# Weight loads beside planned pieces instead of in runs of one per piece

## The diff under test

A function `load_plan` replaces the runs. For every part of a weight it finds the first and the last piece that uses it. A part may go out from the last use of its own memory, and no longer only after the whole buffer's last tile. From there, loads are spread evenly, at most 3 pieces apart, to be out 6 pieces (AHEAD) before the first use; where that can't be met, they go out at once. The small `lB` load now goes with part 4 of `wfs`, not part 0. The first two F tiles of each group but the last are placed one step later in ORDER.

```diff
-        lead = 1 if last else (3 * p) // 7 + f % 2
+        lead = (1 if last else (3 * p) // 7 + f % 2) - (p == 0 and not last)
...
+def load_plan(items):
+    pieces = [(it[1], it[2]) for it in items if it[0] == "P"]
+    first, last = {}, {}
+    for p, (tile, k) in enumerate(pieces):
+        if tile[0] == "F":
+            parts = [("F", tile[1], 4 * k + q) for q in range(4)]
+        else:
+            parts = [("R", ring_no(tile), k)]
+        for part in parts:
+            first.setdefault(part, p)
+            last[part] = p
+    free, plan, at = {}, {}, -9.0
+    for part in first:
+        old = (part[0], part[1] - (1 if part[0] == "F" else 2), part[2])
+        if old in last:
+            free.setdefault(last[old], []).append(part)
+    ready = []
+    for p in range(len(pieces)):
+        ready = sorted(ready + free.get(p, []), key=lambda part: (first[part], part[2]))
+        room = [(first[part] - AHEAD - p) / (n + 1.0) for n, part in enumerate(ready)]
+        while ready and (p - at >= min(room + [3.0]) or first[ready[0]] <= p + AHEAD):
+            plan.setdefault(p, []).append(ready.pop(0))
+            at = p
+            room = [(first[part] - AHEAD - p) / (n + 1.0) for n, part in enumerate(ready)]
+    return plan
...
-                if k == 0:
+                if k == 4:
                     E.dma_start(lB[:, :], lBi[i, :, :]).then_inc(sem["lb_in"], 16)
...
-                    if base_next:
-                        E.wait_ge(sem["pj_mm"], done)
-                        load_base(*base_next.pop(0))
-                    if ring_next:
-                        E.wait_ge(sem["pj_mm"], done)
-                        load_ring(*ring_next.pop(0))
+                    for kind, n, k in PLAN.get(done - 1, []):
+                        E.wait_ge(sem["pj_mm"], 64 + done)
+                        if kind == "F":
+                            load_base(n, k)
+                        else:
+                            i, r = (n + 2) // 4, (n + 2) % 4
+                            load_ring(n, (i, 8 + i, 16 + i, 24 + i)[r], k)
```

More of the change, by code:

```diff
@@ L27 @@
 LAST_LAG = 4.0
+AHEAD = 6
 NF = NH * 16
@@ L263, in count_order, with ring_no @@
     return ends, bank, prev, holder[:2]
+def ring_no(tile):
+    kind, i = tile[0], tile[1]
+    if i == 0:
+        return {"K": 0, "V": 1}[kind]
+    return {"K": 4 * i - 2, "V": 4 * i - 1, "Q": 4 * i + (tile[3] if kind == "Q" else 0)}[kind]
+def load_plan(items):
[23 more added lines that the diff above has]
+    return plan
 def build_program():
@@ L284, in build_program @@
     ENDS, BANK, PREV, LEFT = count_order(ORDER)
+    PLAN = load_plan(ORDER)
     with ExitStack() as stack:
@@ L347, in build_program @@
             sem[n] = en(nc.semaphore(n))
[L349 to L354, removed]
         def ring_chunks(k):
@@ L802, in gpsimd_program @@
                 load_base(0, k)
-            ring_next, base_next, done = [], [], 64
+            done = 0
             for it in ORDER:
                 if it[0] == "P":
-                    tile, k = it[1], it[2]
-                    i = tile[1]
-                    while tile[0] == "F" and base_next and base_next[0][1] < 4 * k + 4:
-                        load_base(*base_next.pop(0))
-                    while tile[0] != "F" and ring_next and ring_next[0][0] == ring_no(tile) and ring_next[0][2] <= k:
-                        load_ring(*ring_next.pop(0))
-                    done += 1
-                    nxt = {("K", i, 1): (4 * i, 16 + i), ("V", i, 1): (4 * i + 1, 24 + i),
-                           ("Q", i, 1, 0): (4 * i + 2, i + 1), ("Q", i, 1, 1): (4 * i + 3, 9 + i)}.get(tile)
-                    if k == 3 and nxt is not None and nxt[0] <= 4 * (NH - 1) + 1:
-                        E.wait_ge(sem["pj_mm"], done)
-                        ring_next += [(nxt[0], nxt[1], q) for q in range(4)]
-                    if tile[0] == "F" and base_no(i, tile[2]) % 16 == 15 and k == 1 and i < NH - 1:
-                        E.wait_ge(sem["pj_mm"], done)
-                        base_next += [(i + 1, q) for q in range(8)]
-                    if base_next:
-                        E.wait_ge(sem["pj_mm"], done)
-                        load_base(*base_next.pop(0))
-                    if ring_next:
-                        E.wait_ge(sem["pj_mm"], done)
-                        load_ring(*ring_next.pop(0))
+                    done += 1
+                    for kind, n, k in PLAN.get(done - 1, []):
[5 more added lines that the diff above has]
+                            load_ring(n, (i, 8 + i, 16 + i, 24 + i)[r], k)
                 elif it[0] == "O" and step_of(it[1])[2] == 1:
```

## The computation

```python
xn = _layernorm(x, axis=-1)                       # x: 4 x 2048 x 4096
# attention: 32 query heads, 16 key/value heads, head size 128, causal
q = (xn @ Wq.T + bq); k = (xn @ Wk.T + bk); v = (xn @ Wv.T + bv)
w = softmax(where(causal, (q k^T) * SCALE, -inf))
s = w @ v
# gate: a dense layer plus a low-rank part chosen by a router
base = einsum('bsd,od->bso', xn, base_W)
logits = einsum('bsd,ed->bse', xn, router_W)      # top 2 of 8
inc = low-rank part of the two chosen experts
g = silu(base + inc * 2)
return x + s * g
```

## Baseline

| what | value |
|---|---|
| median of three runs | 1830.54 us |
| profiled execution: time, span of the slowest core | 1828.96 us, 1827.4 us |
| spans of the 8 cores | 1810.8 to 1827.4 us |
| busy PE / DVE / ACT / POOL | 92% / 40% / 31% / 14% |
| chain that ended last: PE / DMA / DVE | 69% / 15% / 6% |
| one K, V or Q piece in that chain, at full clock | 1.73 us |
| time from issue to landing of a `pp<-pp` transpose | 2.3 / 4.0 / 13.4 us (least, median, most) |
| the same for a part of `wr`, of `wfs` | at most 15.5 us, at most 17.0 us |

### Its profile

The page is one execution under the profiler, slowest core; times in us unless marked ns, Lnnn a source line. Parts: engine busy times, 40 slices in busy tenths (PEclk is TensorE's granted clock), DMA queues, the critical chain, the costliest instruction groups (busy, mean ns, idle before and its releaser), DMA issues.

```text
span 1827.4 us, 35227 instructions; the slowest of 8 cores (1810.8 to 1827.4 us)
## 1 busy us (share of the span) xinstructions
PE 1687.2 (92%) x11496; PEld 1025.4 (56%) x11696; DVE 722.5 (40%) x1655; ACT 559.6 (31%) x1072; POOL 262.5 (14%) x345
## 2 busy tenths in 40 slices
PE   2799999999999999989999899999999899998886
PEld 0244456756656566646656466655666466654565
DVE  0655324443433334333433333333333343333455
ACT  3444023333322233222332223322323232323333
POOL 3000201121111111120211211120201211121001
PEclk9999999999999999999999999999999999999998
DMA  9990548796776766694774966685857957677447
GB/s 154 170 169 4 73 66 117 103 134 83 99 91 92 102 96 91 90 134 70 109 88 71 122 90 98 87 113 85 105 79 94 124 82 104 92 91 108 77 82 105
DMA packets 429917, 180.23 MB, mean 99 GB/s; under 512 B 316464, under 2 KB 424112, under 8 KB 425392
## 3 DMA queue, kind: packets, MB, share of 16 engines
q0 software_dynamic: 116688, 85.55, 37.0%
q1 hardware_dynamic: 308960, 75.63, 28.9%
q10 hardware_dynamic: 4096, 16.79, 3.9%
HBM read 154.35 MB, written 33.55 MB: 103 GB/s over the span
## 4 chain that ended last, share of the span: by engine, by line
PE 69%; DMA 15%; DVE 6%; issue 5%; ACT 2%; SPq 2%; ACTq 0%; DVEq 0%; POOL 0%; POOLq 0%
PE pj L402 37%; PE pj L414 19%; DMA pp<-pp 14%; PE Ob L531 5%; PE S L519 5%; DVE negm L620 2%; ACT pp L741 2%; DMA xn<-xb 2%; SPq L863 1%; PE S L453 1%; DVE xn L560 1%; DVE xn L562 1%; PE pj L420 1%; DVE S L618 1%; DVE gt L648 0%
## 5 line engine op out<-in xcount | busy, mean ns | idle before, releaser
L402 PE MATMUL pj<-xn,wr 128*128 128x512 bf16 x3706 | 874.8, 385 | 22.9 <-DVE xn L562 15.5
L402 PEld LDWEIGHTS pj<-xn,wr 128*128 128x128 bf16 x3840 | 372.7, 99 | 443.4 <-issue 54.3
L741 ACT ACTIVATE pp<-S,negm 128x1024 bf16<-128x1024 f32 (+2 forms) x378 | 323.9, 858 | 653.0 <-DVE negm L624 422.1
L414 PE MATMUL pj<-wfs,xn 128*128 128x256 bf16 x4096 | 476.6, 274 | 0.9 <-DVE gt L630 0.7
L414 PEld LDWEIGHTS pj<-wfs,xn 128*128 128x128 bf16 x4096 | 399.2, 98 | 67.4 <-issue 1.8
L620 DVE TENSOR_REDUCE negm<-S 128x1 f32<-128x1024 f32 (+2 forms) x378 | 343.3, 908 | 217.4 <-PE S L519 188.5
L835 POOL DMA_DIRECT2D out<-gt x128 | 110.5, 863 | 1081.8 <-DVE gt L648 1077.5
L648 DVE SCALAR_TENSOR_TENSOR gt<-Ob,rcp,gt 128x128 f32<-128x128 f32 x256 | 89.8, 351 | 382.7 <-PE Ob L531 354.8
L531 PE MATMUL Ob<-vt,pp 128*128 128x128 bf16 x2176 | 168.9, 220 | 65.5 <-DMA pp<-pp 55.1
L531 PEld LDWEIGHTS Ob<-vt,pp 128*128 128x128 bf16 x2176 | 141.3, 98 | 118.8 <-issue 82.2
L519 PE MATMUL S<-kT,qT 128*128 128x512 bf16 (+3 forms) x577 | 151.2, 347 | 12.8 <-ACT pp L741 6.8
(11 more groups left out here) (77 smaller groups left out, 439.0 us busy)
## 6 DMA issues: line engine op xcount, KB each, us to landing
wr<-wkqv POOLq DMA_DIRECT2D x120, 256.0 KB, 7.2
xn<-xb POOLq DMA_DIRECT2D x16, 1024.0 KB, 71.5
out<-xsel ACTq DMA_DIRECT2D x128, 128.0 KB, 2.8
wfs<-wf POOLq DMA_DIRECT2D x64, 256.0 KB, 9.7
out<-gt POOLq DMA_DIRECT2D x128, 128.0 KB, 4.0
pp<-pp SPq DMA_TRANSPOSE x384, 4.0
wfs<-wkqv POOLq DMA_DIRECT2D x2, 1024.0 KB, 67.8
kT<-wkqv POOLq DMA_DIRECT2D x1, 512.0 KB, 73.4
```

The lines of the kernel that those rows point to most:

```text
L402: m = nc.tensor.matmul(dst[:, :], w[:, 128 * ch:128 * ch + 128], xn[:, ts, ch, :], start=(k == 0 and no == 0), stop=(k == 3 and no == 7))
L414: m = nc.tensor.matmul(dst, xn[:, tb // 4, ch, 128 * (tb % 4):128 * (tb % 4) + 128], wfs[:, 256 * ch:256 * ch + 256], start=(ch == 0), sto ...
L741: nc.scalar.activation(probs(n, k0, k1), scores(n)[:, 0:k1 - k0], AF.Exp, bias=negm[:, top:top + 1], scale=1.0, accum_out=rsum[:, c + h:c ...
```

## Expected

From the second head group on, TensorE was taken to set the time, waiting for transposes of the probabilities behind runs of weight parts. Waits 23 us plus clock 8 us minus late weights 7 us gave net 24 us: 1806 us, between 1782 and 1828.

## Measured

The edit saved 2.4% of the run time.

The kernel after takes 1786.88 us (median) against 1830.6 us: the ratio is 0.9763, 95% interval 0.9744 to 0.9782, so 43.7 us less. In some executions of every kernel here four of the eight cores, sometimes all, show a lower granted clock and the time is longer (one of the four of the kernel after took 1994.37 us); the ratios and intervals leave these out. The profiled execution took 1786.79 us. The spans of the eight cores lay between 1810.8 and 1827.4 us before and lie between 1772.0 and 1785.2 us after.

The account below looks back on a forecast made before the run.

Parts of the forecast that it names:

- runs of weight parts fill the DMA engines: Windows where GpSimd issues a run of weight parts: DMA share 0.98 to 1.39, against 0.41 in a quiet 20 us window.
- a transpose behind them needs 7 to 13 us instead of 4: Transposes of the probabilities behind a run of weight parts: 7 to 13 us instead of 4.0, so an output matmul stands still.
- some 43 of the 55.1 us: TensorE's waits for transposes from the second head group on: some 43 us left after about 12 us out of reach.
- a little over half of them, 23 us: TensorE's waits for transposes within reach, some 43 us: a little over half, 23 us, counted on as gain.
- the gate's eight parts would stay fairly dense: Gate weight loads: their memory comes free only at a group's end, so only a little over half the waits go.
- about 12 us lay out of reach: Of the 55.1 us of waits, about 12 us fall after the last weight load or outside its reach.
- the cost of the half clock: Windows like those with runs, once per group: about 0.09 of 40 us, 3.6 us, or 25 us over seven groups.
- the third: Share of the 25 us clock cost, beyond the waits, that should come back: a third, 8 us.
- the price on the other side: Weights that now land late once per group: 1 us each, 7 us set against the gain.
- The prediction's way to a slower kernel: Parts six pieces ahead land after first use, 5 us new waits per group: 1850 us; slower by over 0.2%: chance 0.09.

## Looking back

### Why the prediction was right on the cause and short on the size

**The main cause.** The gain comes from the spacing of the weight loads. Sent in runs, four and more 256 KB parts were in flight for 119 us per core, and 42 of the 384 DMA transposes of the probabilities took over 8 us; sent apart, these are 4 us and 9 transposes. TensorE's wait for transposes fell from 51.8 to 25.2 us in the mean, and from 55.1 to 29.6 us on core 4, which had been the slowest. With the parts of the same plan sent together in fours, with the order and the bytes kept, the time was that of the kernel before (ratio 1.0013, interval 0.997 to 1.0056). With the plan alone, without the move of the gate tiles, it was 1790.7 and 1794.9 us in two runs, and with that move alone 0.9973 of the kernel before (0.9938 to 1.0008).

**Right: what bounds the kernel, and what would act on it.** The prediction said that runs of weight parts fill the DMA engines, that a transpose behind them needs 7 to 13 us instead of 4, and that an output matmul stands still. Transposes issued with no load in flight took 3.6 us in the mean in the kernel before, with one 6.0, with two 6.7, with three 7.8 and with four or more 10.1 us. Size does not explain it: those of 1024 columns alone took 4.1 us with none and 10.5 us with four or more. Each of the 337 transposes of over 8 us on the eight cores overlapped a load. The Trainium skill, page "DMA: Bandwidth & Descriptors", section "Queues, rings and completion order", says that each DMA engine takes turns, packet by packet, between the queues that have work for it; transposes and loads are on two queues here, and that a transpose takes longer beside one load (6.0 us) than beside none (3.6 us) agrees with it. Whether the step from 6.0 to 10.1 us comes from a smaller share for the transpose, or only from loads that stay beside it for longer, no run here tells.

**Right in size, but not for the reason given: the waits.** The prediction held some 43 of the 55.1 us to be within reach and counted on a little over half of them, 23 us; 25.5 us went on core 4, 26.7 us in the mean. It expected no more because the gate's eight parts would stay fairly dense. The traces show the reverse: the waits beside the gate's loads went most. Waits whose transpose overlapped a gate load (and often others) fell from 28.0 to 6.7 us per core, though the gate's last four parts still go out within 5.5 us; waits whose transpose overlapped only loads of K, V and Q fell from 16.4 to 10.5 us; those with no load beside them stayed (7.5 and 8.0 us). That the sum of the waits came out close is in part luck. The estimate that about 12 us lay out of reach was a little high: with a quarter of each part loaded, 7.1 to 10.5 us of waits remain.

**Mis-sized: the clock.** The prediction put the cost of the half clock at 25 us and let a third of it, 8 us, come back. The cost was about right, the share wrong. Between 240 us and 25 us before the end, core 4 spent 44.4 us at half clock before and 6.8 us after. Half of the 37.6 us less is 18.8 us. The row that shows the price is the chain's: 24 matmuls took 6.89 us where the clock had fallen, and 5.18 us at full clock. The page "TensorE: Matmul & The Clock Gate" of the Trainium skill, section "Terms", puts the penalty at the throttled time times the share of the clock that is withheld, which is a half here; the trace agrees, as the 18.8 us and the 25.5 us of waits make 44.3 us, and the core's span fell by 42.3 us. The term that failed is the third, for which the prediction gave no reason: the wait fell by 46% on this core and its low clock by 85%, and in the mean of all cores the wait by 51% and the low clock by 77% (31.1 to 7.3 us). The clock fell behind stops such as the 2.28 and 1.92 us that stood close together in the kernel before, and what the plan took away was above all such large stops. Take waits for transposes that start within 8 us of the first as one stop (a choice of this count alone). In the same stretch of all eight cores there were 52 stops of 2.5 us or more before, and the clock fell beside or right behind 38 of them; after, there were 12, with 6. Of smaller stops there were 160 before, 22 of them with a fall of the clock, and 136 after, with 8.

**Wrong: the price on the other side.** The prediction put down seven microseconds for weights that land late. None did. The plan's shortest distance between a load and its first use is seven pieces; in the trace that is 11.8 us or more from issue to use, and no part landed later than 4.7 us before its use (on the six cores whose trace lacks no matmul). From 235 us on the loads landed within 10.9 us at the latest on any core, where in runs they had taken up to 19.0 us; four or more were in flight for 4 us instead of 119. The prediction's way to a slower kernel, 1850 us, set the worst landing times of the old runs, 15 to 17 us, against the new distance, but the change shortens those times as well.

**The sum.** On core 4, 25.5 us of waits and 18.8 us of clock make 44.3 us, and its span fell by 42.3 us (1827.4 to 1785.1). In the mean of all cores 26.7 us and 11.9 us make 38.6 of 41.4 us. The prediction's sum was 23 + 8 - 7 = 24 us, for 1806 us; the measured 1786.88 us is inside the given range, near its fast end. Of the 20 us between the two sums on core 4, the clock makes 10.8 us, the price that was not paid 7 us, and the waits 2.5 us.

### What to carry to other kernels

When a latency-bound transfer shares the DMA engines with bulk loads, look at how many loads are in flight at once, and not only at the mean traffic. On core 4, windows of 20 us at a DMA share of 0.9 or more cost 1.9 us of TensorE's time in the mean with the loads in runs (22 windows between 240 and 1760 us, 0.1 to 5.5 us each) and 0.9 us with the loads spread (17 windows, 0.1 to 3.7 us). Loads that nobody waits for still have a price: three quarters of their bytes cost 28 us here even when spread, as the kernel with a quarter of each part shows. So send them early, and as evenly as their memory and their first use allow. And when the waits that stop TensorE are in short clusters, count the clock that falls behind them as part of the gain, with its own size: here three quarters of the low clock went when half of the waits did.

### What was not expected of the hardware

The median transpose hid the whole effect. With the loads in runs and with the loads spread, it took nearly the same time (4.0 and 4.1 us), and the DMA engines were busy at the turns either way (a share of 0.98 to 1.39 and of 0.97 to 1.07 in the windows above); the slow tail tells them apart: the 95th percentile is 9.7 us before and 7.4 us after. Loads of a quarter of the size bring that percentile to 5.7 us and the kernel to 1758.98 us (it then computes with incomplete weights), so 28 us still lie in the traffic of these loads, in the kernel that was already relieved of their bunching.
